# A four-layer graph network with layer two's mask and slope, an output bias and the start constants made by another engine

## The edit

- Layer two: the bfloat16 product of the mask is gone. ScalarE writes 0.2 x logit, a new VectorE step (`lk1`) takes the maximum with the logit out of PSUM, and `e1` adds the mask, made by a step of its own (`neg1`), with the row maximum as before.
- Layer three: the two bias products are gone; VectorE adds the bias (`y2a`) and then does the ReLU and residual (`y2b`).
- The unit matrix comes from VectorE (an index row built by doubling, transposed by one matmul, compared). The weight preparation is split into steps placed among the others.
- The flag is made within the order of steps, with a matmul in place of the reduction over partitions; the last three norms of layers three and four run on VectorE.
- The order of all steps is laid out anew; the ring of adj is 5 in place of 3, and that of eq1 7 in place of 8. Loads are separate steps.

```diff
-    "sync": [("load", -56), ("aside", 7895), ("store", 10433)],
...
-    "vector": [("masks", 1356), ("e0", 1451), ("m0", 1454), ("eq1", 2286), ("s0", 2779), ("r0", 2808), ("y0", 2874),
-        ("b0", 2988), ("e1", 4438), ("r1", 5067), ("h1", 5145), ("y1a", 5222), ("y1b", 5250), ("b1", 5281),
-        ("e2b", 5940), ("e2a", 6048), ("r2", 6531), ("onT2", 7345), ("y2", 7452), ("b2", 7671), ("vals3", 9383),
-        ("y3", 9754), ("b3", 9762)],
...
+    "sync": [("ld_adj", 6246), ("ld_xT", 7147), ("ld_w", 7855), ("ld_x", 8877), ("aside", 18117), ("store", 20057)],
...
+    "vector": [("masks", 7820), ("e0", 9394), ("m0", 9657), ("s0", 11111), ("r0", 11317), ("y0", 11359),
+        ("b0", 11371), ("neg1", 11434), ("eq1", 11696), ("flag_a", 11932), ("lk1", 12576), ("e1", 12587),
+        ("r1", 13085), ("h1", 13110), ("y1a", 13286), ("y1b", 13307), ("b1", 13354), ("e2b", 13943), ("e2a", 13983),
+        ("r2", 14478), ("onT2", 15510), ("y2a", 15668), ("y2b", 15758), ("b2", 15821), ("end_norm2", 16359),
+        ("flag_b", 17049), ("vals3", 17298), ("y3", 17582), ("b3", 17918), ("end_norm3", 19104)],
...
-    "adj": 3, "x": 3, "xT0": 2, "neg0": 3, "neg1": 3, "neg2": 6, "eq1": 8, "xw0": 3, "s2row": 2, "p0": 2, "p0T": 2,
+    "adj": 5, "x": 3, "xT0": 2, "neg0": 3, "neg1": 3, "neg2": 6, "eq1": 7, "xw0": 3, "s2row": 2, "p0": 2, "p0T": 2,
...
+AT_END = 3
+GRAPHS = {
+    **{step: (0, 1) for step in ("ld_w", "prep_a", "prep_b", "prep_c", "prep_d",
+                                 "c_prep_a", "c_prep_b", "c_prep_c", "c_prep_d")},
+    **{step: (-1, 0) for step in ("flag_a", "flag", "flag_b")},
+    **{step: (0, -AT_END) for step in ("norm2", "norm3")},
+    **{step: (-AT_END, 0) for step in ("end_norm2", "end_norm3")},
+}
...
-    "z1": [("b", "e1_ready")],
+    "z1": [("b", "leaky_ready")],
...
+            def ld_xT(n):
                 free(sp, "xT0", n, "wh_ps")
                 sp.dma_start(xT0(n), t["xT"][n]).then_inc(sem(f"xT_loaded{n % RING['xT0']}"), 16)
+
+            def ld_x(n):
                 free(sp, "x", n, "y0_ready")
                 sp.dma_start(x_in(n), x_v[n]).then_inc(sem(f"x_loaded{n % RING['x']}"), 16)
-                if n == WEIGHTS_AFTER:
-                    sp.wait_ge(sem("dve_setup"), 2)
-                    for dst, src in weight_loads:
-                        sp.dma_start(dst, src).then_inc(sem("weights_loaded"), 16)
+
+            def ld_w(n):
+                sp.wait_ge(sem("rows_zeroed"), 1)
+                for dst, src in weight_loads:
+                    sp.dma_start(dst, src).then_inc(sem("weights_loaded"), 16)
...
+                pe.wait_ge(sem("index_step"), 5)
+                pe.matmul(ps[:, 3, 0:P], index[0:1, :], ones_row[:, :], start=True, stop=True)\
+                    .then_inc(sem("setup_pe"), 1)
...
+            def flag(n):
+                o = bank("flag", n)
+                bank_free(pe, "flag", n)
+                pe.wait_ge(sem("excess_ready"), 2)
+                pe.matmul(o[0:1, 0:1], excess[:, :], xw0_all[:, 0, 0, D + 2:D + 3], start=True, stop=True)\
+                    .then_inc(sem("excess_ps"), 1)
...
-                pe.wait_ge(sem("masks_ready"), n + 1)
-                pe.matmul(o, ident_bf[:, :], neg1(n).rearrange("p t n -> p (t n)"), start=True, stop=False)
                 pe.wait_ge(sem("tT_sb"), n + 1)
                 for k in range(T):
                     last = pe.matmul(o[:, k * N:(k + 1) * N], tT(n)[:, k * P:(k + 1) * P], xT1(n),
-                                     start=False, stop=(k == T - 1))
+                                     start=True, stop=True)
...
-                    pe.wait_ge(sem("split_step"), 8)
                 o = bank("wo2", n)
                 bank_free(pe, "wo2", n)
                 pe.wait_ge(sem("onT_sb"), n + 1)
                 for k in range(T):
-                    pe.matmul(o[:, k * D:(k + 1) * D], onT(n)[:, k * P:(k + 1) * P], l2_w[:, WO],
-                              start=True, stop=False)
-                    last = pe.matmul(o[:, k * D:(k + 1) * D], ones_bf[:, :], bo_parts[:, :],
-                                     start=False, stop=True)
+                    last = pe.matmul(o[:, k * D:(k + 1) * D], onT(n)[:, k * P:(k + 1) * P], l2_w[:, WO],
+                                     start=True, stop=True)
...
-                nc.scalar.activation(relu(n).rearrange("p t n -> p (t n)"), bank("z1", n), ACT.Relu,
-                                     scale=(1.0 - SLOPE) / SLOPE).then_inc(sem("relu_ready"), 1)
+                nc.scalar.activation(relu(n).rearrange("p t n -> p (t n)"), bank("z1", n), ACT.Copy,
+                                     scale=SLOPE).then_inc(sem("relu_ready"), 1)
...
+                for k in range(8):
+                    last = nc.vector.memset(index[:, k:k + 1], float(k))
+                last.then_inc(sem("index_step"), 1)
+                nc.vector.memset(ones_row[:, :], 1.0)
+                for k, size in enumerate((8, 16, 32, 64)):
+                    dve.wait_ge(sem("index_step"), k + 1)
+                    last = nc.vector.tensor_scalar(index[:, size:2 * size], index[:, 0:size], float(size), None, ALU.add)
+                    last.then_inc(sem("index_step"), 1)
+                nc.vector.memset(lift[:, P - 1:P], 0.0)
                 nc.vector.memset(xw0_all[:, :, :, D + 2:D + 3], 1.0)
                 nc.vector.memset(xw1_all[:, :, :, 2 * D:2 * D + 1], 1.0)
                 for x_all in (x1_all, x2_all, x3_all):
                     nc.vector.memset(x_all[:, :, :, D:D + 1], 1.0)
-                dve.wait_ge(sem("dve_setup"), 2)
-                nc.vector.memset(last_row[0:1, P - 1:P], 1.0)
+                dve.wait_ge(sem("setup_pe"), 1)
+                nc.vector.tensor_tensor(ident[:, :], index[:, :], ps[:, 3, 0:P], ALU.is_equal)\
+                    .then_inc(sem("consts_ready"), 1)
                 dve.wait_ge(sem("consts_ready"), 1)
-                nc.vector.tensor_copy(ident_bf[:, :], ident[:, :]).then_inc(sem("consts_ready"), 1)
-
-            def setup_biases():
...
+                nc.vector.tensor_copy(lift[:, 0:P - 1], ident[:, 1:P]).then_inc(sem("index_step"), 1)
+                dve.wait_ge(sem("index_step"), 6)
+                nc.vector.tensor_scalar(lift[:, 0:P - 1], lift[:, 0:P - 1], ident[:, 0:1], None, ALU.subtract)\
+                    .then_inc(sem("consts_ready"), 1)
...
             def masks(n):
                 dve.wait_ge(sem(f"adj_loaded{n % RING['adj']}"), 16 * (n // RING["adj"]) + 16)
                 free(dve, "neg0", n, "neg2_ready")
-                nc.vector.tensor_scalar(neg0(n), adj_in(n), 0.0, NEG_INF, ALU.is_equal, ALU.mult)
-                free(dve, "neg1", n, "z_ps")
-                nc.vector.tensor_scalar(neg1(n), adj_in(n), 0.0, NEG_L1 / SLOPE, ALU.is_le, ALU.mult)\
+                nc.vector.tensor_scalar(neg0(n), adj_in(n), 0.0, NEG_INF, ALU.is_equal, ALU.mult)\
                     .then_inc(sem("masks_ready"), 1)
+
+            def neg1_(n):
+                dve.wait_ge(sem(f"adj_loaded{n % RING['adj']}"), 16 * (n // RING["adj"]) + 16)
+                free(dve, "neg1", n, "e1_ready")
+                nc.vector.tensor_scalar(neg1(n), adj_in(n), 0.0, NEG_L1, ALU.is_le, ALU.mult)\
+                    .then_inc(sem("neg1_ready"), 1)
...
+            def lk1(n):
+                dve.wait_ge(sem("z_ps"), n + 1)
+                dve.wait_ge(sem("relu_ready"), n + 1)
+                o = bank("z1", n).rearrange("p (t n) -> p t n", t=T)
+                nc.vector.scalar_tensor_tensor(out=relu(n), in0=o, scalar=1.0, in1=relu(n), op0=ALU.mult, op1=ALU.max)\
+                    .then_inc(sem("leaky_ready"), 1)
+
             def e1(n):
-                dve.wait_ge(sem("relu_ready"), n + 1)
+                dve.wait_ge(sem("leaky_ready"), n + 1)
+                dve.wait_ge(sem("neg1_ready"), n + 1)
                 free(dve, "p1", n, "pT_ps1")
-                o = bank("z1", n)
-                for k in range(T):
-                    last = nc.vector.tensor_tensor_reduce(p1(n)[:, k, :], o[:, k * N:(k + 1) * N], relu(n)[:, k, :],
-                                                          -SLOPE, HIGHEST, ALU.add, ALU.min, nmax1(n)[:, k:k + 1])
+                for k in range(T):
+                    last = nc.vector.tensor_tensor_reduce(p1(n)[:, k, :], relu(n)[:, k, :], neg1(n)[:, k, :],
+                                                          -1.0, HIGHEST, ALU.add, ALU.min, nmax1(n)[:, k:k + 1])
...
-            def y2(n):
+            def y2a(n):
                 dve.wait_ge(sem("wo_ps"), n + 1)
                 free(dve, "y", n, "x3_ready")
                 o = bank("wo2", n)[:, 0:T * D].rearrange("p (t d) -> p t d", t=T)
-                nc.vector.scalar_tensor_tensor(out=y_t[2](n), in0=o, scalar=0.0, in1=x2(n)[:, :, 0:D], op0=ALU.max, op1=ALU.add)\
-                    .then_inc(sem("y2_ready"), 1)
+                nc.vector.tensor_tensor(y_t[2](n), o, bo_row[:, :].rearrange("p (t d) -> p t d", t=1)
```

(173 more changed lines are left out.)

29 lines of the change are left out of this document (2 added, 27 removed), and 23 rows, old and new, of the table PLAN.

## What the kernel has to compute

```python
# layer one (graph attention): Wh = h @ W.T
e = leaky_relu(s1[:, :, None] + s2[:, None, :], 0.2); e = where(adj == 0, -inf, e)
h = softmax(e) @ Wh
# layer two
h = feat @ W
logits = swap(h @ a_1) + h @ a_2 + (h @ a_12) @ swap(h)
e = leaky_relu(logits, 0.2); e = where(adj > 0, e, -9e15)
out = elu(feat @ W_1 + (softmax(e) @ feat) @ W_2)
# layer three: 4 heads, softmax over masked q k^T, then
out = relu(out @ Wo + bo)
# layer four (relations): adj holds 0 and 1 here, so only relation 1 has edges;
# whether adj has a value over 1 is found on the chip (the flag)
out = relu(sum_r (adj == r) @ ((x W + b_r) * sigmoid(x W Wg + bg_r)))
```

## The kernel as it stood

| | |
|---|---|
| device time, median of 3 runs (range) | 519.46 us (518.91 to 519.73) |
| profiled execution: own time / span | 518.74 us / 516.9 us |
| busy share TensorE / VectorE / ScalarE / GpSimd | 93% / 77% / 82% / 61% |
| mean granted TensorE clock | 0.984 |
| matmuls on TensorE | 3964 |
| L963, VectorE, sum of a PSUM and an SBUF tile, 128x256 | 417 ns |
| L849, VectorE, comparison of adj, 128x512 | 417 ns |
| start to 20 us: GpSimd idle ahead of the unit matrix (L1085) | 7.4 us |
| start: TensorE waiting for the unit matrix (L442) | 3.6 us |
| 5 to 60 us: TensorE waiting for a layer norm of GpSimd (L400 for L1140) | 9.2 us |
| last three stores of the output, issue to landing (median of the last six) | 1.8 us |

### Its profile

One profiled execution on the slowest core, in us unless ns is written; L12 is line 12 of the kernel. 1 busy time (PEld: TensorE's weight loads), 2 busy tenths in 40 slices (PEclk: granted clock), 3 DMA queues, 4 the chain that ended last, 5 costly groups with the idle time before them and its releaser, 6 DMA issues. The chain is left out here.

```text
span 516.9 us, 14050 instructions
## 1 busy us (share of the span) xinstructions
PE 478.7 (93%) x3964; PEld 411.4 (80%) x3964; DVE 397.7 (77%) x1558; ACT 425.1 (82%) x1261; POOL 317.7 (61%) x717
## 2 busy tenths in 40 slices
PE   3767899999999999999999999999999999999880
PEld 2556788888888898888888888888888888888660
DVE  3486788889888888889888888888987888766540
ACT  2444999989988888999898888898998988898740
POOL 3054456566766766666666676766676676664562
PEclk9988999999999999999999999999999999999996
DMA  6121101122122211222122221122212200000111
GB/s 188 30 83 41 42 13 53 53 63 61 55 63 62 62 44 37 58 63 63 52 64 62 63 58 31 49 63 62 63 52 64 62 23 22 22 22 22 32 32 30
DMA packets 40220, 26.92 MB, mean 52 GB/s; under 512 B 2641, under 2 KB 39889, under 8 KB 40146
## 3 DMA queue, kind: packets, MB, share of 16 engines
q1 hardware_dynamic: 40146, 26.03, 17.4%
HBM read 17.63 MB, written 8.39 MB: 50 GB/s over the span
## 5 line engine op out<-in xcount | busy, mean ns | idle before, releaser
L744 ACT ACTIVATE p<-p,nmax 128x256 f32<-128x256 f32 x256 | 126.6, 498 | 0.4 <-DVE nmax L941 0.4
L1140 POOL TENSOR_SCALAR x<-y,minus_mean,rstd 128x128 f32<-128x128 f32 x256 | 114.7, 458 | 17.7 <-issue 15.9
L1122 POOL TENSOR_TENSOR rstd<-ve,minus_half 128x2 f32<-128x2 f32 x128 | 101.9, 796 | 0.0
L941 DVE CUSTOM_DVE_ANT_0 p<-ps,neg 128x256 f32<-128x256 f32 x256 | 92.7, 419 | 6.6 <-PE ps L520 6.6
L1115 POOL TENSOR_SCALAR ve<-stats 128x2 f32<-128x2 f32 x128 | 24.7, 193 | 110.8 <-DVE stats L854 105.6
L753 ACT COPY p2T<-ps 128x512 f32<-128x512 f32 x128 | 75.0, 595 | 0.0
L531 PE MATMUL ps<-ident,p 128*128 128x128 f32 x512 | 71.7, 273 | 1.5 <-ACT p L744 1.5
L531 PEld LDWEIGHTS ps<-ident,p 128*128 128x128 f32 x512 | 57.4, 141 | 3.2 <-DVE nmax L941 1.4
L977 DVE SCALAR_TENSOR_TENSOR y<-ps,x 128x256 f32<-128x256 f32 x32 | 13.7, 427 | 56.6 <-PE ps L576 56.6
L854 DVE BATCH_NORM_STATS2 stats<-y 128x6 f32<-128x256 f32 x128 | 53.2, 415 | 2.3
L662 ACT COPY xT<-ps 128x256 f32<-128x256 f32 x96 | 36.6, 382 | 17.6 <-PE ps L400 17.1
(11 more groups left out here) (134 smaller groups left out, 1232.3 us busy)
## 6 DMA issues: line engine op xcount, KB each, us to landing
adj_in<-in_adj_dram SPq DMA_DIRECT2D x32, 256.0 KB, 3.0
xT<-in_xT_dram SPq DMA_DIRECT2D x32, 128.0 KB, 2.8
x_in<-in_x_dram SPq DMA_DIRECT2D x32, 128.0 KB, 3.0
x_aside<-x SPq DMA_DIRECT2D x32, 128.0 KB, 2.2
out_dram<-x SPq DMA_DIRECT2D x32, 128.0 KB, 1.8
l_w<-in_l_w_dram SPq DMA_DIRECT2D x1, 257.0 KB
l_w<-in_l_w_dram SPq DMA_DIRECT2D x1, 256.0 KB
first_w<-in_first_w_dram SPq DMA_DIRECT2D x1, 129.0 KB, 2.2
```

Source lines behind the costliest of these rows:

```text
L744: last = nc.scalar.activation(p2(n)[:, k, a, :], p2(n)[:, k, a, :], ACT.Exp, bias=nmax2(n)[:, k, a:a + 1], scale=-1.0, accum_out=sum2(n)[: ...
L941: last = nc.vector.tensor_tensor_reduce(p2(n)[:, k, a, :], bank("sc2", n, a)[:, k * N:(k + 1) * N], neg2(n)[:, k, :], -1.0, HIGHEST, ALU.a ...
L1122: nc.gpsimd.tensor_tensor(rstd[layer](n), ve[layer](n), minus_half[:, :], ALU.pow)\
L1140: last = nc.gpsimd.tensor_scalar(dst[:, k, 0:D], y_t[layer](n)[:, k, :], minus_mean[layer](n)[:, k:k + 1], rstd[layer](n)[:, k:k + 1], ALU ...
```

## On the chip

Faster: a run takes 3.8% less time than it did.

The kernel takes 499.69 us after the change (median of 4 runs, 498.26 to 500.85) against 519.6 us before (4 runs, 518.91 to 520.16): a ratio of 0.9616, 95% interval 0.9588 to 0.9644, 19.9 us faster. The profiled execution took 500.85 us with a span of 499.1 us.

A forecast was written before the change was run, and what follows sets the result against it. TensorE was taken to bound the kernel where layers two and three change. Sum: 519.5 - 11 (products) - 4.5 (end) - 3 (start) + 3 (waits) = 504 us, 8 times in 10 between 498 and 511.

The forecast's parts named there:

- TensorE bounds it: Layers two and three: TensorE is full, so removing mask and bias products, 0.34 us a graph times 32, saves about 11 us.
- Two engines at 93 to 94% and two more hops: Layers two and three: VectorE and ScalarE near full, plus two added hops, return some 2 to 4 us as waits.
- The way to the other side: VectorE at 94% becomes the pace, 0.8 us a graph of TensorE waits, about 527 us; slower given 0.05.
- At the end about 4.5 us: After the last norm: 5.78 us issue and 0.39 us flag reduction; last store then sets the end; 4.5 us gained.
- At the start 3 us, the unit matrix: Start: unit matrix late by 7.4 us of idle GpSimd, of which TensorE waited 3.6 us; 3 us counted as gain.

The follow-up runs named there:

- e1: Not a run: a VectorE step of the kernel that adds layer two's mask, with the row maximum; no measured kernel time of its own.
- e0: Not a run: a VectorE step of the kernel that gives back the PSUM bank of s2_rows; no measured kernel time of its own.

## Looking back

### Why the prediction was right, and which of its steps missed

The prediction was 504 us (498 to 511), faster; the kernel takes 499.69 against 519.6. The direction and the range hold, but two of the steps that led there were not right, and 504 is as near as it is because misses partly cancel, which is luck: the start gained about 3 us more than was counted, the 3 us of waits didn't come, and some 2.5 us were given back in the drain, where nothing was counted.

The main cause: TensorE is the bound of the steady stretch and lost 0.38 us of work a graph with the mask and bias products, and the new order lets it keep nearly all of that. A graph took 14.43 us before and takes 14.09 now; TensorE is busy 140.00 of 140 us in either. Operations and order belong together. With the new operations in the old order of steps the kernel took 521.57 us, with the old products in the new order 519.27 us, against 519.6 before and 499.69 with both; the old order mended in one place, VectorE's `e1` behind `e0`, gave 512.75 us with the new operations. The rest of the 19.9 us lies at the two ends: about 4.6 us with the early flag and 6 in the first graphs, of which the drain takes some 2.5 back.

- **TensorE bounds it, so work taken there shortens the span, by about 11 us.** Right: 0.34 us a graph, 7.4 us over the 22 graphs measured; over all 32 it would be 10.8. It is a net figure, though. The products were worth 0.38 us (two bias products 0.17 rather than 0.12), and the new order costs TensorE 0.04.
- **Two engines at 93 to 94% and two more hops will hand 2 to 4 us back as waits.** This step failed. It treated waiting as a matter of load, when it was one of place. In the new order TensorE is busy for all of the steady stretch, with VectorE at 131.01 of 140 us. In the old order the same work makes it wait 0.63 us a graph, for PSUM banks that VectorE gives back late: the bank of layer one's row of logits (`s2_rows`), given back by `e0`, and that of layer three's output product (`wo2`), given back by `y2a`. Moving `e1` behind `e0`, with no work taken, cut 8.8 us (521.57 to 512.75).
- **The way to the other side: VectorE becomes the pace and hands TensorE 0.8 us a graph of waits.** With 0.63 us the old order nearly does that, though VectorE is not full there either (126.90 of 140 us). It was given 5 in 100, and what kept it away was the order of steps, of which the prediction speaks only for 20 to 40 us ("the new order may help, and I count nothing").
- **At the end about 4.5 us.** Right: the flag put back alone costs 4.6 us.
- **At the start 3 us, the unit matrix.** Mis-sized and misread. The 4th graph's onT2 starts 7.0 us earlier, about 1 of it from shorter graphs. The first transposes of x1, layer one's output, start at 21.3 us, before at 29.6. With the new operations in the old order and one block of weight preparation they start at 25.8, which leaves 4.5 us for the preparation spread out and the order of the first steps. The other 3.7 us are not all the unit matrix. Before the change VectorE split the output bias into the parts that its bfloat16 products need, ahead of the first graph's sums (timeline of the kernel before):

```profile
21.78 1.13 PE L419 MATMUL ps<-xw,p0T 128*128 128x129 f32 x8 [0.77 <-ACT p0T L693]
24.47 0.74 DVE L833 SCALAR_TENSOR_TENSOR bo_parts<-low_parts,ident,bo_parts 128x128 bf16<-128x128 bf16 x2
25.25 0.16 DVE L880 TENSOR_SCALAR sums<-ps 128x2 f32<-128x2 f32 x1
```

The product was done at 22.91 and the sums started at 25.25. So 2.3 of the 3.7 us went with the bias parts and about 1.4 with the unit matrix and the rest of the setup. The unit matrix didn't need VectorE either: made by GpSimd in the new kernel it is ready at 2.8 us, the first transposes of x1 start at 20.4, and the time is 500.81 us.
- **Nothing was counted for the drain.** From the 26th onT2 on the trace is 3.4 us shorter, where the flag (3.9 us in the same stretch) and six graphs at 0.34 us would give 5.9. It is the new order that gives this back, not the added work: the last six onT2 take 69.5 us after the change and 67.6 before, but with the new operations in the old order 68.1, and 67.9 with `e1` behind `e0`. Which wait it is stays open.

One limit of these runs: the kernels with products put back ran in an order laid out without them. They show that this order holds no gain for the old operations, not how fast the old operations could be in an order of their own. Their first 60 us can't be compared closely either: with the mask product back the mean granted clock was 1.00 from 20 to 60 us, where it was 0.91 before and after the change and 0.88 with the new operations in the old order.

### What to carry to other kernels

Where one engine is full and others are near full, an operation moved between engines has two prices: its time, and when it gives back the buffers that its neighbours take next. Look up, for each PSUM bank that the full engine asks for, which instruction of another engine returns it, and place that instruction before longer ones that return nothing. Cost a product on TensorE by the distance between the starts of its neighbours on both sides, with and without it, as the matmul that follows may also come late.

### What the runs showed of the hardware that was not expected

- A partition_all_reduce at the very end of the program goes with a standstill of GpSimd at its start: 7.43 us ahead of affine_select before the change, 7.63 us ahead of a tensor_scalar when the flag alone was put back. Without the reduction in the program, and with affine_select in it, the gap is 0.22 us. What GpSimd does in it no run shows. In the new order it does not hold up the start: with it the first transposes of x1 start at 20.0 us, without it at 21.3. Ahead of the reduction itself GpSimd stands for another 5.85 to 6.02 us. The Trainium skill, page GPSIMD Engine Reference, section Instruction dispatch, says that the first call to a freshly loaded kernel pays a load of about 6 us for which the profile shows no instruction; the gap at the end of the program has that length, the one at the start is longer.
- The layer norms of GpSimd (L1140 before, L1213 after) take 458 ns each before, 512 ns after, and 557 ns with the new operations in the old order; `e1`, which now reads two SBUF tiles in place of one in PSUM and one in SBUF, takes 438 ns after and 475 ns in the old order, 418 before. The Trainium skill, page SBUF — State Buffer, section SBUF: two separate sides, says that a VectorE operation with two SBUF inputs and a GpSimd operation that reads SBUF lock each other out of one shared port pair. The slower `e1` agrees with it in direction. The norms alone don't show it: with the old operations in the new order they take 503 ns, and with the new ones in the old order but `e1` behind `e0` 512 ns (`e1` 435), so when they run counts as well. No run here isolates the port.
- TensorE work in one graph depends on its order: 14.05 us in the old, 14.09 in the new. The eight matmuls of layer four (L616) hold the next off by 1.00 us behind the matmuls of L586, 32 wide (202.18 to 203.18); in the old order, behind others, it is 0.89 us (204.38 to 205.27).
